# Gate tiles among the shared ups, slots filled from the scan's buffer, five folding buffers, weights loaded earlier

**Profile.** The page is one execution under the profiler, slowest core; times in us unless marked ns, Lnnn a source line. Parts: engine busy times, 40 slices in busy tenths (PEclk is TensorE's granted clock), DMA queues, the critical chain, the costliest instruction groups (busy, mean ns, idle before and its releaser), DMA issues.

```text
span 3472.8 us, 40502 instructions; the slowest of 8 cores (3379.3 to 3472.8 us)
## 1 busy us (share of the span) xinstructions
PE 2992.8 (86%) x14224; PEld 1460.0 (42%) x14224; DVE 1351.3 (39%) x1832; ACT 1147.4 (33%) x1519; POOL 938.7 (27%) x627
## 2 busy tenths in 40 slices
PE   4569999998179999999989968774899999999899
PEld 2123333333074455555544423321844555555344
DVE  6248888787043311111112226565533111111122
ACT  3258888888032222222221022220322222222110
POOL 2556666666002101111117400000021011111074
PEclk9779999999558999999999989887589999999999
DMA  8659968999902279999965130000212799999653
GB/s 230 195 122 118 119 93 110 128 131 154 174 19 73 99 249 310 312 319 311 320 230 171 61 97 0 1 1 0 74 73 109 258 309 317 308 320 311 234 184 127
DMA packets 112706, 588.22 MB, mean 169 GB/s; under 512 B 10331, under 2 KB 34203, under 8 KB 91003
## 3 DMA queue, kind: packets, MB, share of 16 engines
q0 software_dynamic: 37040, 406.15, 45.7%
q1 hardware_dynamic: 51838, 167.37, 15.2%
q10 hardware_dynamic: 23632, 12.12, 1.3%
HBM read 557.95 MB, written 156.95 MB: 206 GB/s over the span
## 4 chain that ended last, share of the span: by engine, by line
PE 75%; DMA 10%; DVE 6%; issue 2%; another core or an unknown queue 2%; POOL 2%; ACT 1%; SPq 1%; DVEq 0%; POOLq 0%; ACTq 0%
PE psum L1023 13%; PE psum L1222 10%; PE psum L1206 10%; PE psum L1194 10%; PE psum L632 8%; PE psum L1042 6%; DMA DIAG<-dgd 5%; PE psum L1372 5%; PE psum L876 2%; DMA WFB<-bW 2%; PE psum L1224 2%; PE psum L1208 2%; PE psum L1396 1%; PE psum L885 1%
## 5 line engine op out<-in xcount | busy, mean ns | idle before, releaser
L1023 PE MATMUL psum<-XNT,FWR 128*128 128x512 bf16 x2048 | 455.5, 386 | 37.5 <-DMA FWR<-swb 37.5
L813 POOL TENSOR_TENSOR RING<-RING,CBT 128x1024 f32<-128x1024 f32 x160 | 340.8, 2140 | 206.2 <-ACT RING L704 206.1
L1239 ACT ACTIVATE HB<-psum,RT 128x256 bf16<-128x256 f32 x368 | 174.6, 474 | 634.9 <-PE psum L1194 621.5
L1120 POOL DMA_INDIRECT FWR<-w1b,RTI x46 | 43.3, 942 | 1174.1 <-DVE RT L973 577.5
L1206 PE MATMUL psum<-FWR,XST 128*128 128x512 bf16 x1472 | 349.2, 380 | 0.0
L1222 PE MATMUL psum<-FWR,HB 128*128 128x512 bf16 x1472 | 349.2, 380 | 0.0
L632 PE MATMUL psum<-RING,DIAG 128*128 128x512 f32 x640 | 316.2, 621 | 36.9 <-POOL RING L813 20.5
L1194 PE MATMUL psum<-XST,FWR 128*128 128x256 bf16 x2944 | 333.3, 274 | 3.4 <-DVE XST L1253 3.1
L1253 DVE COPY XST<-psum 128x1024 bf16<-128x1024 bf16 x92 | 59.3, 686 | 708.0 <-PE psum L1171 708.0
L746 DVE SCALAR_TENSOR_TENSOR RING<-psum,CF,RING 128x1024 f32<-128x1024 f32 x256 | 320.1, 1277 | 12.1 <-ACT RING L688 11.9
L1023 PEld LDWEIGHTS psum<-XNT,FWR 128*128 128x128 bf16 x2048 | 202.6, 99 | 287.8 <-issue 53.8
(11 more groups left out here) (180 smaller groups left out, 3354.9 us busy)
## 6 DMA issues: line engine op xcount, KB each, us to landing
yd<-YS SPq DMA_DIRECT2D x92, 512.0 KB, 3.8
FWR<-swb SPq DMA_DIRECT2D x12, 2048.0 KB, 20.3
XSL<-xsd SPq DMA_DIRECT2D x46, 512.0 KB, 19.2
WFB<-bW SPq DMA_DIRECT2D x32, 512.0 KB, 4.2
w1b<-fW POOLq DMA_DIRECT2D x8, 2048.0 KB, 26.7
w3b<-fW POOLq DMA_DIRECT2D x8, 2048.0 KB, 28.2
w2b<-fW POOLq DMA_DIRECT2D x8, 2048.0 KB, 26.4
swb<-fSw POOLq DMA_DIRECT2D x6, 2048.0 KB, 28.2
```

Source lines behind the costliest of these rows:

```text
L813: po.inc(e.tensor_tensor(r[:, :], r[:, :], CBT[:, i * 1024:(i + 1) * 1024], ALU.mult), "p", q)
L1023: mm = e.matmul(bank(2 * m + ic % 2), w[m][:, kc * 1024 + ic * 128:kc * 1024 + (ic + 1) * 128], XNT[:, kc * 2048 + tc * 512:kc * 2048 + (t ...
L1239: ac.inc(e.activation(HB[t % 2][:, hc * TILE:(hc + 1) * TILE], bank(2 + hc % 2)[:, 0:TILE], AF.Silu, bias=RT[:, B1S + t * 8 + hc:B1S + t * ...
```

**Old kernel.**

| | us |
|---|---|
| median of 3 runs | 3466.29 (3452.34 to 3471.7) |
| profiled execution | 3474.93 |
| its span, slowest core (of 8: 3379.3 to 3472.8) | 3472.8 |
| TensorE busy | 2992.8 (86%) |
| VectorE, ScalarE, GpSimd busy | 1351.3, 1147.4, 938.7 |

**Computes.**

```python
x = x + attn_a(layernorm(x))
x = x + ffn(layernorm(x))
x = x + attn_b(layernorm(x))
x = x + ffn(layernorm(x))

def attn_a(x):   # 16 states
    lifted = tanh(relu(x @ Wl1 + bl1) @ Wl2 + bl2)
    xt = relu(concat(x, lifted) @ Wf1 + bf1) @ Wf2 + bf2
    B, C = xt @ W2 + b2, xt @ W3 + b3
    delta = softplus(xt @ W1 + b1)
    h = exp(-celu(delta * A)) * state_init + xt * delta * B     # one step, for every state
    return sum over states of C * h

def ffn(x):      # 8 experts, the best 2 of each token
    scores = softmax(x @ gate_w.T); weights, idx = top_k(scores, 2)
    xs = x * weights
    y = sum over the 2 experts of (silu(xs @ w1.T + b1) @ w2.T + b2) * (xs @ w3.T + b3)
    z = silu(x @ sw1.T) * (x @ sw2.T) @ sw3.T                   # shared, inner width 2048
    return y + z

def attn_b(x):   # 16 heads, sequence axis is the batch of 4, causal
    q, k, v = (x @ Win.T + bin) * gamma
    return ((softmax(q k / 8) v * alpha) @ Wout.T + bout) * linear_gamma
```

**Patch.** In the feed-forward stage, four gate tiles run first, and the other twelve stand among the ups of the first two shared groups; the ranks stand among the ups of the third group, and the order of the downs changes with a third product buffer. The slots are filled with rows of the scan's input (`XTB`) in three DMAs, and the wait for it moves from VectorE to SyncE, ahead of the loads of the shared weights, which are now issued near the end of the scan, and for the second feed-forward stage near the end of the projections of attention b. Folding uses five buffers for the first 24 blocks and two for the last eight; the products for B and C move from GpSimd to VectorE, and W1 is loaded after fold 23. The weights of attention b are loaded at the end of the first feed-forward stage, as their buffers come free.

```diff
+        WFB = [at(f"WFB{i}", [128, 1024], F32, offset=(P + 36864 if i < 2 else S0 + 2048 - 8192) + 4096 * i) for i in range(5)]
+        WSC = [at(f"WSC{i}", [128, 1024], F32, offset=(S0 + 14336, P + 69632)[i]) for i in range(2)]
+        XSB = [at(f"XSB{i}", [128, 1024], BF16, offset=G + 2048 * i) for i in range(8)]
+        PRB = [at(f"PRB{i}", [128, 4096], BF16, offset=G + (24576, 16384, 36864)[i]) for i in range(3)]
...
+        def fold_buffer(u):
+            return u % 5 if u < 24 else u % 2
...
-            for j in range(4):
-                for u in range(8 * j, 8 * j + 8):
-                    fold_gpsimd(e, u)
-                e.wait_ge(ac.sem, ac.of("cm", j))
...
-                po.inc(e.tensor_tensor(A_BC[:, :], A_BM[:, :], C16[:, j * 512:(j + 1) * 512], ALU.mult), "bc", j)
+            for u in range(32):
+                fold_gpsimd(e, u)
+                if u == 23:
+                    e.wait_ge(po.sem, po.of("fold", 23))
+                    ld_a1.inc(e.dma_start(out=AK[:, 1024:9216].rearrange("p (a b) -> p a b", b=1024),
...
-            def clear_slots():
-                n = SLOTS * TILE * 8 // 256
...
+            def fill_slots(i):
+                n = min(2048, SLOTS * TILE - 2048 * i) // 128
+                st_z.inc(e.dma_start(out=bass.AP(dr["xsd"], 2048 * 1024 * i, [[n * 1024, 128], [1, n * 1024]]),
+                                     in_=XTB[:, 0:n * 1024]), "all" if i == 2 else i)
...
-                if q == 144:
-                    clear_slots()
+                if q in (152, 184, 216):
+                    fill_slots((q - 152) // 32)
...
+            e.wait_ge(te.sem, te.of("xt", 15))
+            e.wait_ge(st_z.sem, st_z.of("all"))
+            shared_sync(e, 0, 0)
...
         def gate_tensor(e, f):
+            for i in range(4):
+                tile(i)
+            for tc in range(2):
+                e.wait_ge(ac.sem, ac.of("xnt", f, 4 * tc + 3))
+                for ic in range(8):
+                    shared_up(e, f, 0, tc, ic)
+                    if ic < 6:
+                        tile(4 + 6 * tc + ic)
             logits(NTI - 1)
+            e.wait_ge(ac.sem, ac.of("xnt", f, NTI - 1))
+            for ic in range(8):
+                shared_up(e, f, 0, 2, ic)
+                if ic == 1:
+                    ranks()
+            shared_down(e, f, 0, 0)
+            shared_down(e, f, 0, 1)
+            for ic in range(8):
+                shared_up(e, f, 0, 3, ic)
+            shared_down(e, f, 0, 2)
+            shared_down(e, f, 0, 3)
...
         def gate_vector(e, f):
-            if f == 0:
-                e.wait_ge(st_z.sem, st_z.of("all"))
+            norm(0)
+            for i in range(4):
+                normed(i)
+            norm(1)
+            norm(2)
+            normed(4)
+            normed(5)
+            for ic in range(8):
+                shared_product(e, f, 0, 0, ic)
+                if ic == 5:
+                    norm(3)
+                if ic != 4 and ic != 5:
+                    normed(6 + ic if ic < 4 else 4 + ic)
+            for ic in range(8):
+                shared_product(e, f, 0, 1, ic)
+                if ic < 4:
+                    normed(12 + ic)
...
+        def shared_up(e, f, h, tc, ic):
+            u = tc * 8 + ic
+            if u > 1:
+                e.wait_ge(ve.sem, ve.of("prod", f, h, u - 2))
+            for m in range(2):
+                g = 72 * h + m
+                if u == 0:
+                    ld = ld_sw[wbuf(f, g)]
+                    e.wait_ge(ld.sem, ld.of(f, g))
+                for kc in range(NCK):
+                    mm = e.matmul(bank(2 * m + ic % 2), FWR[wbuf(f, g)][:, kc * 1024 + ic * 128:kc * 1024 + (ic + 1) * 128],
...
+        def b_weights(e):
+            ld_bo.inc(e.dma_start(out=BWO[:, :], in_=dr["wab"][:, 24576:32768]), "all")
+            for part in (1, 2, 0):
+                b = B_SLOT[part]
+                e.wait_ge(te.sem, te.of("wdone", 0, 72 + b))
+                ld_bw[part].inc(e.dma_start(out=BWQ[:, b * 8192:(b + 1) * 8192],
...
         def b_sync(e):
+            ld_br.inc(e.dma_start(out=BRW[:, :], in_=dr["bqb"][:, :]), "all")
+            e.wait_ge(te.sem, te.of("qkv", column(15, 5)))
+            shared_sync(e, 1, 0)
```

More of the change, by code:

```diff
@@ L186, in build_once @@
         ld_bi = Sig(ctx, nc, "bias_rows_loaded", values, 16)
-        ld_wf = [Sig(ctx, nc, f"weight_b{i}_loaded", values, 16) for i in range(2)]
+        ld_wf = [Sig(ctx, nc, f"weight_b{i}_loaded", values, 16) for i in range(5)]
         st_wf = [Sig(ctx, nc, f"weight_b{i}_stored", values, 16) for i in range(2)]
@@ L201, in build_once @@
         ld_yg = [Sig(ctx, nc, f"results{i}_gathered", values, 16) for i in range(4)]
-        ld_bw = Sig(ctx, nc, "weights_b_loaded", values, 16)
+        ld_bw = [Sig(ctx, nc, f"weights_b{i}_loaded", values, 16) for i in range(3)]
+        ld_br = Sig(ctx, nc, "bias_rows_b_loaded", values, 16)
+        ld_bo = Sig(ctx, nc, "output_weights_b_loaded", values, 16)
         st_o = Sig(ctx, nc, "output_stored", values, 16)
@@ L289, in fold_sync @@
                 st_wf[u % 2].inc(e.dma_start(out=dr["wab"][:, FOLDS[u] * 1024:(FOLDS[u] + 1) * 1024], in_=WOB[u % 2][:, :]), u)
[L290 to L293, removed]
+                if u in (7, 15):
+                    e.wait_ge(ld_g.sem, ld_g.of(u // 8 + 1))
+                    scales(u // 8 + 2)
+                if u + 5 < 24:
+                    load(u + 5)
+                for w in range(24, 32):
+                    former = [v for v in range(w) if fold_buffer(v) == fold_buffer(w)][-1]
+                    if former == u:
+                        load(w)
         def fold_gpsimd(e, u):
+            g, b = u // 8, fold_buffer(u)
+            scale = WSC[g % 2]
             if u == 0:
-                e.wait_ge(ld_g.sem, ld_g.of(2))
+                e.wait_ge(ld_g.sem, ld_g.of(0))
                 e.wait_ge(ld_al.sem, ld_al.of("all"))
-                po.inc(e.tensor_tensor(WSC[:, :], WSC[:, :], WFB[1][:, :], ALU.mult), "value_scale")
+                po.inc(e.tensor_tensor(scale[:, :], scale[:, :], WFB[1][:, :], ALU.mult), "value_scale")
                 e.wait_ge(po.sem, po.of("value_scale"))
             elif u % 8 == 0:
-                e.wait_ge(ld_g.sem, ld_g.of((0, 1, 3)[u // 8 - 1]))
-                if u == 8:
-                    po.inc(e.tensor_scalar_mul(WSC[:, :], WSC[:, :], 0.125), "query_scale")
+                e.wait_ge(ld_g.sem, ld_g.of(g))
+                if g == 1:
+                    po.inc(e.tensor_scalar_mul(scale[:, :], scale[:, :], 0.125), "query_scale")
                     e.wait_ge(po.sem, po.of("query_scale"))
-            e.wait_ge(ld_wf[u % 2].sem, ld_wf[u % 2].of(u))
+            e.wait_ge(ld_wf[b].sem, ld_wf[b].of(u))
             if u > 1:
                 e.wait_ge(st_wf[u % 2].sem, st_wf[u % 2].of(u - 2))
-            po.inc(e.tensor_tensor(WOB[u % 2][:, :], WFB[u % 2][:, :], WSC[:, :], ALU.mult), "fold", u)
+            po.inc(e.tensor_tensor(WOB[u % 2][:, :], WFB[b][:, :], scale[:, :], ALU.mult), "fold", u)
         def a1_sync(e):
@@ L878, in logits, with tile @@
                 te.inc(m, "logit", f, i)
-            for i in range(NTI):
+            def tile(i):
                 e.wait_ge(ve.sem, ve.of("f_xn", f, i))
-                if i > 1:
+                if i > 4:
+                    e.wait_ge(ac.sem, ac.of("xnt", f, i - 1))
+                elif 1 < i < 4:
                     e.wait_ge(ac.sem, ac.of("xnt", f, i - 2))
                 for dc in range(NCK):
-                    m = e.transpose(PS[i % 2][:, dc * 128:(dc + 1) * 128], F_XN[i % 2][:, dc * 128:(dc + 1) * 128], ID32)
+                    m = e.transpose(gate_bank(i)[:, dc * 128:(dc + 1) * 128], F_XN[i % 2][:, dc * 128:(dc + 1) * 128], ID32)
                 te.inc(m, "f_tr", f, i)
@@ L888, in gate_tensor, with ranks, tile @@
                     logits(i - 1)
-            logits(NTI - 1)
[L891 to L900, removed]
+            def ranks():
+                ohb = rt(PA, 64).bitcast(BF16)
+                e.wait_ge(ve.sem, ve.of("ohb", f))
+                e.matmul(bank(7)[:, 0:128], TRI, ohb, start=True, stop=False)
+                for i in range(NTI - 1):
+                    e.matmul(bank(7)[:, (i + 1) * 8:128].rearrange("p (t e) -> p t e", e=8), ONEB,
+                             ohb[:, i * 8:(i + 1) * 8].unsqueeze(1).to_broadcast([128, NTI - 1 - i, 8]),
+                             start=False, stop=(i == NTI - 2))
+                for i in range(NTI):
+                    m = e.matmul(bank(7)[:, 128:136], ONEB, ohb[:, i * 8:(i + 1) * 8], start=(i == 0), stop=(i == NTI - 1))
+                te.inc(m, "rank", f)
+            for i in range(4):
[6 more added lines that the diff above has]
+                        tile(4 + 6 * tc + ic)
+            logits(NTI - 1)
+            e.wait_ge(ac.sem, ac.of("xnt", f, NTI - 1))
[9 more added lines that the diff above has]
+            shared_down(e, f, 0, 3)
```

(183 more changed lines are left out.)

138 lines of the change are left out of this document (43 added, 95 removed).

**After the run.** Faster: a run takes 3.9% less time than it did.

The kernel after takes 3331.39 us (median of 4 runs) against 3464.95 us for the kernel before in the same comparison: a ratio of 0.9614, 95% interval 0.9578 to 0.965, about 134 us. In one of the 4 runs (3500.51 us) the cores of one die were held back; such runs are left out of every ratio and of the times of the experiments, and without this one the median is 3331.29 us.

The account below looks back on a forecast made before the run. TensorE was taken to bound most of the kernel, but mostly to wait where the change acts. The terms 76 + 50 + 37 + 12 = 175 us off 3466 gave 3290 us, range 3235 to 3345.

Parts of the forecast that it names:

- the clearing of the empty slots: End of the scan: filled from few large pieces, the clear ends before the scan does; 76 of the 81.4 us wait saved.
- gate tiles among shared ups: Both feed-forward stages: twelve tiles at full clock take about 2.5 us, not 5.0; 25 us per stage, 50 us in all.
- folding: First stage, GpSimd: five buffers remove most of 55.6 us idle for 24 of 32 folds; 37 us saved.
- the weights of attention b: Attention b: the 11.6 us wait on its bias rows and weights goes; 12 us saved.
- the shared loads would lose time by waiting for the fill: First gate: shared weights wait for the clear, which may give back some microseconds; 75 us gate stall in the slower case.
- its way to a slower kernel: Scan: large pieces slow diagonal loads by over 25 us in five steps, late shared weights stall the gate; about 3490 us; slower 0.03.
- the 5 us subtracted for stalls: Gate: norms, products and the routing chain on VectorE hold up the ups; 5 us off the 30 us saved per stage.

**Why the prediction was right, and where it was too high.**

The prediction was 3290 us with a range of 3235 to 3345 us, as a sum of 76 us for the clearing of the empty slots, 50 us for gate tiles among shared ups, 37 us for folding and 12 us for the weights of attention b. The measured time is 3331.39 us, about 134 us saved where 175 us were booked. It lies 14 us inside the upper end of the range; three of the four terms were booked too high and none clearly too low, so no two errors hid each other.

The main cause is that the first gate no longer waits for the clearing of the slots. Before, VectorE waited 81.4 us for it at the end of the scan, and all other engines with it, although the slots are needed only by the dispatch of the rows, more than 100 us later. With that one wait dropped from the old kernel, and its small pieces kept, the kernel took 3385.84 us, a ratio of 0.9767 (0.9739 to 0.9795): 80 us of the 134. On the two cores of that run where the clear still landed late (370.5 and 378.1 us after its issue), nothing was lost by it: their spans were 3369.7 and 3364.6 us, where the six cores of the kernel before with a late clear had 3444.5 to 3472.8 us.

1. The clearing: size nearly right, reason half wrong. The prediction counted on large pieces being over before the scan ends. They are, in under 62 us each, but they are not needed for the gain: the kernel after with the old small pieces, and only the dispatch waiting for them, took 3319.6 us. Nor do small pieces crawl by themselves. Put back into the new kernel, they landed after 304 to 308 us on all eight cores when the shared loads waited for them, and after 380 to 387 us on all eight when these loads did not wait. In the kernel before, the shared loads and the last casts of weights were issued 300 to 306 us after the clear, just as it was about to land: on six cores it then took 380 to 390 us, on the other two 310 us, and these two cores ended 62 to 94 us before the others. The wait was a short remainder, drawn out by what the end of the scan releases; a few microseconds decide, and what share of it the casts had was not tried apart. The prediction also feared that the shared loads would lose time by waiting for the fill. They lost none: the fill had landed by 808.4 us, and they were issued at 820.3 us.

2. A price that was not booked: the large pieces slow the scan. The prediction had this as its way to a slower kernel, through the loads of the diagonals. In the second part of the scan (from about 560 us) these loads took 54.1 us beside the large pieces against 46.1 us beside the small, and TensorE waited for them for 29.7 us against 14.3 us over the kernel. Three kernels of this case have the large pieces and three the small ones with no wait ahead of the norms. The scan, from its first W1 matmul to the norms, took 680.6 to 698.6 us on the 24 cores of the first and 670.0 to 680.6 us on the 24 of the second, and on every core TensorE waited longer for the diagonals with the large pieces (21.5 to 41.3 us) than on any with the small (6.8 to 18.0 us). With the large pieces put alone into the old kernel its time was about 3405 us instead of the 3385.84 us with the wait dropped, 19 us more. In the kernel after the price is about 12 us (3331.29 less 3319.6 us); the intervals of these two ratios overlap, so for the whole kernel it is less sure than for the scan. So the clearing gave 80 less 12, 68 us, where 76 were booked. The Trainium skill, DMA: Bandwidth & Descriptors, section "Queues, rings and completion order", says that each DMA engine goes round its queues and drains a whole packet of one before it turns to the next. The runs here agree with it in so far as a queue's landing time depends on what stands in the other queues (46.1 to 54.1 us for the same 640 KB); the turns themselves no trace here shows.

3. The gate: the mechanism was right, the 5 us subtracted for stalls were too few. A tile was to fall from 5.0 to 2.5 us; it fell to 0.87 + 1.69 = 2.56 us, as the clock was 1.00 among the ups and 0.50 in line. Booked were 25 us for each stage, and the traces of the slowest cores show 17.9 and 13.3 us; with the tiles, the ranks, the downs and the dispatch's rows put back into the old order in both stages the kernel took 3362.87 us, so the new order is worth 32 us, where 50 were booked. The prediction looked for the loss at the norms and the routing chain, which held TensorE for 2.0 us at the ranks. The largest loss found is elsewhere: the downs of the first two groups took 38.5 us for 27.6 us of work in both stages. They wait for the residual adds, and these for the rows copied for the dispatch. The loss is not on every core: in the first stage these downs took 27.8 and 28.1 us on cores 4 and 7 of the same execution, and from the norms to the first routed matmul the eight cores took 241.7 to 253.4 us, against 271.1 to 272.0 us in the old order, 18 to 20 us less on cores 0 to 3 and 26 to 30 us less on cores 4 to 7. ScalarE waited for the dispatch to free its row buffers on both kinds of core (19.9 us on the slowest, 18.1 us on core 7), so that wait alone does not explain the loss. What does stays open; no run moved the rows or the downs alone.

4. Folding: 37 us booked, 23.6 us measured (the scan's first matmul starts at 171.6 instead of 195.2 us). The prediction let most of GpSimd's 55.6 us of idle time go; 40.5 us are left. The five buffers cut the waits for the blocks' loads from 45.1 to 23.5 us, but two prices were put at nothing. The folded blocks still go out through two buffers, and the folds now wait 16.6 us for these stores, where before they waited for none. And the buffers for the loads lie in part in W1's place, so W1 is loaded only behind fold 23; two folds later a block waited 12.84 us for its own load. That the W1 load is what held it up is argued from the order of the lines, and neither price was tried apart.

5. Attention b: 12 us booked for loading its weights ahead, 13.1 us measured between the same two points of the chains. Of these, 11.3 us lie ahead of the first projection, which starts 18.8 us after the stage does instead of 30.1 us. This part was read from the chains and not tried alone.

With the measured terms the sum is 80 + 32 + 24 + 13 - 12 = 137 us, the first two and the last from runs, the others from the two traces, against 134 us measured, so no large part is unexplained.

**What to carry to other kernels.**

Before speeding up a transfer that is waited for, ask who needs its result: a wait moved behind the work that does not need it gave here all that a better transfer gave, without the better transfer's price for the others. A transfer that nearly fits into its stage can become a long wait, because the next stage starts its own loads beside its remainder; then two cores wait 4 and 6 us for it and the other six 76 to 87 us. When work is interleaved to keep TensorE busy, follow the side products too (here the rows for the dispatch), since what waits for them can give back part of what was meant to be hidden. When one wait of an engine is removed, look for the next one behind it: with more buffers for their loads, the folds waited for their stores.

**What the runs showed of the hardware that was not expected.**

- A transfer of 11776 KB in pieces of 512 bytes took 302 to 310 us or 370 to 390 us, with nothing between on the 32 cores of four kernels. With the next stage's loads held back until it had landed it was early on all eight cores, and with these loads issued some 255 us after its own issue, late on all eight; where they were issued 300 to 308 us after it, both occurred.
- Pieces of many KB land sooner (4 MB in under 62 us) but take that from others: the diagonals' 640 KB took 51.4 to 54.1 us (medians of three kernels) beside them and 44.5 to 47.1 us (four kernels) beside small pieces, where a step of the scan takes about 43 us (an estimate, 693.1 us by 16 steps), and TensorE's waits for them grew.
- TensorE counted as busy for 70.00 of 70.00 us of gate tiles and was granted 0.50 of its clock throughout, the lower of its two levels (1.2 of 2.4 GHz); with a shared up between each two tiles the same tiles had 1.00.
